# One fused pass per expert for the weighted values, and a later place for the second gate's bounds

**Profiler page.** How to read it: one execution, slowest core, us unless ns; L and a number is a source line. 1 busy time by engine, 2 the same in 40 slices (tenths; PEclk the granted TensorE clock), 3 DMA queues, 4 the chain that set the end, 5 groups by cost and what they waited for, 6 DMA issues and landing times.

```text
span 214.7 us, 3633 instructions; the slowest of 8 cores (209.9 to 214.7 us)
## 1 busy us (share of the span) xinstructions
PE 196.3 (91%) x1196; PEld 170.2 (79%) x1196; DVE 155.3 (72%) x301; ACT 139.3 (65%) x303; POOL 126.3 (59%) x76
## 2 busy tenths in 40 slices
PE   7399899897999998999999999997989999599994
PEld 2157678696998987997988899765889989499993
DVE  2679699869976699678667978577875579933544
ACT  3472687985798988868878778867465465344230
POOL 0066538874989998987769930006359499366000
PEclk9889999999999999999999999999999999979999
DMA  6999920898003004019200000000503537200001
GB/s 144 275 310 332 303 97 3 216 319 288 12 0 101 0 6 191 0 31 280 86 3 0 2 3 0 0 3 0 221 0 105 198 140 246 91 34 0 3 0 49
DMA packets 6498, 21.96 MB, mean 102 GB/s; under 512 B 848, under 2 KB 1360, under 8 KB 6480
## 3 DMA queue, kind: packets, MB, share of 16 engines
q1 hardware_dynamic: 6480, 21.73, 31.7%
HBM read 21.46 MB, written 0.26 MB: 101 GB/s over the span
## 4 chain that ended last, share of the span: by engine, by line
PE 45%; DVE 16%; DMA 13%; POOL 9%; issue 6%; ACT 6%; SPq 3%; ACTq 0%; DVEq 0%; POOLq 0%
PE PS L377 12%; PE PS L378 11%; PE PS L379 11%; DMA raw_v<-wv 7%; DMA raw_d<-wd 6%; PE PS L454 5%; POOL gu_lo L1108 4%; PE PS L440 3%; DVE sinx L905 3%; DVE sinx L904 2%; POOL rot_f L1135 2%; ACT prob L678 2%; POOL rot_lo L1108 2%; PE PS L575 2%; DVE o_lo L887 1%
## 5 line engine op out<-in xcount | busy, mean ns | idle before, releaser
L1108 POOL TENSOR_TENSOR gu_lo<-raw_gu,gu_hi 128x768 fp32r<-128x768 f32 x16 | 31.2, 1966 | 22.9 <-ACT gu_hi L612 22.9
L1108 POOL TENSOR_TENSOR rot_lo<-rot_f,rot_hi 128x768 fp32r<-128x768 f32 x14 | 25.8, 1843 | 16.8 <-ACT rot_hi L612 16.8
L1135 POOL TENSOR_TENSOR rot_f<-cosx,sinx 128x768 f32<-128x768 f32 x14 | 28.9, 2063 | 3.8 <-DVE sinx L905 3.7
L678 ACT ACTIVATE prob<-PS,negmax 128x512 f32<-128x512 f32 (+1 forms) x32 | 18.4, 578 | 14.6 <-DVE negmax L912 14.5
L901 DVE TENSOR_TENSOR cosx<-PS,rope_sb 128x768 f32<-128x768 f32 x16 | 15.3, 957 | 14.6 <-PE PS L379 14.4
L1108 POOL TENSOR_TENSOR qk_lo<-raw_qk,qk_hi 128x512 fp32r<-128x512 f32 x16 | 21.8, 1362 | 2.6 <-ACT qk_hi L612 2.5
L1045 DVE TENSOR_TENSOR hv<-PS,sil 128x384 f32<-128x384 f32 x16 | 8.8, 554 | 19.5 <-PE PS L379 17.1
L377 PE MATMUL PS<-h_hi,qk_hi 128*128 128x512 f32 (+1 forms) x64 | 22.0, 344 | 0.6 <-DVE sinx L905 0.4
L454 PE MATMUL PS<-probT,vals 128*128 128x256 f32 (+3 forms) x120 | 20.2, 311 | 2.5 <-ACT prob L678 2.5
L377 PE MATMUL PS<-gu_hi,h_hi 128*128 128x384 f32 x64 | 22.3, 348 | 0.1
L1108 POOL TENSOR_TENSOR d_lo<-raw_d,d_hi 128x768 fp32r<-128x768 f32 x8 | 14.7, 1839 | 12.7 <-ACT d_hi L612 12.7
(11 more groups left out here) (123 smaller groups left out, 579.6 us busy)
## 6 DMA issues: line engine op xcount, KB each, us to landing
raw_gu<-wgu SPq DMA_DIRECT2D x8, 768.0 KB, 6.9
raw_qk<-wqk SPq DMA_DIRECT2D x8, 512.0 KB, 5.0
raw_d<-wd SPq DMA_DIRECT2D x8, 384.0 KB, 6.1
raw_v<-wv SPq DMA_DIRECT2D x4, 512.0 KB, 10.4
raw_o<-wo SPq DMA_DIRECT2D x4, 512.0 KB, 10.5
wcols_sb<-wcols SPq DMA_DIRECT2D x2, 512.0 KB, 9.3
rope_sb<-rope SPq DMA_DIRECT2D x1, 768.0 KB, 13.6
xn<-x SPq DMA_DIRECT2D x2, 256.0 KB, 4.2
```

The source lines that it names most:

```text
L678: nc.scalar.activation(prob[:, t, 0:KEYS[t]], PS[:, BK_S[t], 0:KEYS[t]], ACT.Exp, bias=negmax[:, m % 2, t:t + 1], scale=-1.0, accum_out=ro ...
L1108: return nc.gpsimd.tensor_tensor(dst, src, hi.bitcast(F32), ALU.subtract)
L1135: nc.gpsimd.tensor_tensor(rot_f[:, :], cosx[:, :], sinx[:, :], ALU.add).then_inc(rotated, 1)
```

**Starting point.**

- time, median of 3 runs: 215.26 us (215.12 to 216.01)
- span of the profiled execution (slowest core): 214.7 us
- spans of the 8 cores: 209.9 to 214.7 us
- busy share PE / DVE / ACT / POOL: 91% / 72% / 65% / 59%
- `times_up`, 16 operations: 8.8 us, mean 554 ns
- `weigh`, 16 operations: 15.2 us, mean 948 ns

**Task.**

```python
gb = (2 * (gb >= 0) - 1) * jnp.maximum(jnp.abs(gb), 0.25)
# experts: E = 32, K = 8 of them per token, H = 256, I = 96
rw, sel = jax.lax.top_k(softmax(x @ router_w.T), K)
rw = rw / jnp.sum(rw, axis=-1, keepdims=True)
for e in range(E):
    w_e = jnp.sum(jnp.where(sel == e, rw, 0), axis=-1)
    h = silu(x @ w_gate[e]) * (x @ w_up[e])
    acc = acc + h @ w_down[e] * w_e[:, None]
return x + gb * acc
```

**Change tried.** From step 2 on, `times_up` and `weigh` are replaced by `times_up_weighed`: four operations of 96 columns, one per expert, each (up x token weight) x silu, done in the step itself. TensorE waits for its semaphore before the transposes. `bound_gate(1)` moves from step 8 to step 14.

```diff
+UNFUSED = 2
...
             def turn_hv(s):
-                pe.wait_ge(hv_weighed, s + 1)
+                if s < UNFUSED:
+                    pe.wait_ge(hv_weighed, s + 1)
+                else:
+                    pe.wait_ge(hv_done, s + 1)
...
+            def times_up_weighed(s):
+                g, t = divmod(s, QT)
+                dve.wait_ge(u_done, s + 1)
+                dve.wait_ge(sil_done, s + 1)
+                reach(dve, hv_turned, s - HV + 1)
+                for e in range(GE):
+                    cols = slice(e * I, (e + 1) * I)
+                    last = nc.vector.scalar_tensor_tensor(hv[:, s % HV, cols], PS[:, BK_UP[s % 2], cols],
+                                                          w_tok[:, t, g * GE + e:g * GE + e + 1], sil[:, s % 2, cols],
+                                                          ALU.mult, ALU.mult)
+                last.then_inc(hv_done, 1)
...
             for s in range(STEPS + 2):
                 if s == 1:
                     weigh(0)
-                if 0 < s < STEPS:
+                if 0 < s < UNFUSED:
                     times_up(s)
-                if 1 < s <= STEPS:
+                elif UNFUSED <= s < STEPS:
+                    times_up_weighed(s)
+                if 1 < s <= UNFUSED:
                     weigh(s - 1)
                 if s >= 2:
                     hv_low(s - 2)
-                if s == STEPS // 2:
+                if s == STEPS - 2:
                     bound_gate(1)
```

**After the run.** The kernel now needs 1.4% less time.

The kernel after took 212.85 us (median of 4 runs, 212.01 to 213.35), the kernel before on the same occasion 215.19 us; the ratio is 0.986, with a 95% interval of 0.981 to 0.991. It is faster, by 2.3 us between the two medians and by 3.0 us by the ratio, whose interval means 1.9 to 4.0 us. All times and ratios here are of comparable executions, those in which no die ran at a lower clock and that lie within 1.5% of the kernel's fastest.

What follows compares the result with a forecast made beforehand. The prediction took TensorE to set the pace in the expert stage, apart from one gap on core 7: 215.3 - 3.9 = 211.4 us, then 211.2 us with shrinking short gaps on all cores; range 209.8 to 212.7 us.

Steps and rivals of the forecast that it cites:

- 3.9 us: Expert stage on core 7, taken as slowest: expected saving, 2.4 us of TensorE gap plus 1.45 us of slow matmuls.
- The gap of 2.4 us goes, and the half clock behind it.: TensorE at 184 to 191 us: 2.4 us idle vanishes, and 1.45 us lost to clock 0.76 behind it returns.
- A fused step is weighed a whole step earlier, so the transposes have no late partner.: Expert steps: weighing follows its own up projection, so TensorE's transposes no longer wait for a late weighing (2.15 us long).
- The fused operations themselves bring nothing on the path: VectorE in expert steps: replacing product and weighing by fused operations was claimed to save no time on the path.
- about 0.2 us for 96 columns, 0.8 for four: Estimated VectorE time of fused operations, from 0.56 us for 384 columns; before, 0.55 + 0.55 to 2.15 us.
- The gate moves to where VectorE idles and GpSimd has finished.: Second gate's four operations go where VectorE idles about 2 us a step and GpSimd has finished.
- the tail: Last step of the expert stage: stays bound by TensorE's order, so it gains nothing.
- 215.3 - 3.9 = 211.4 us.: Whole kernel: time before, 215.3 us, less the 3.9 us expected on core 7, gives 211.4 us.
- cannot fall much below: Floor for the slowest core: cores 0 and 5 end at 210.5 and 210.3 us, unless they gain as well.
- The further 0.2 us for short gaps on all cores: All cores: a little shrinking of short gaps, taking the sum from 211.4 to 211.2 us.

**Why the forecast direction and place were right, and 3.9 us was too much.**

**Main cause.** VectorE was overloaded in one place. Steps 8 and 9 of the expert stage, with the bounding of the second gate between them, kept VectorE busy for 9.8 us on the slowest core (177.05 to 186.84 us), while TensorE needs 7.0 us for two steps. TensorE ran dry for 2.4 us and then ran at half clock for a while. In the kernel before, on core 7, these are VectorE's first and last operation of the stretch and TensorE's late one:

```profile
177.05 0.56 DVE L1045 TENSOR_TENSOR hv<-PS,sil 128x384 f32<-128x384 f32 x1 [1.44 <-PE PS L379]
...
186.30 0.54 DVE L1083 TENSOR_TENSOR hvT_lo<-PS,hvT_hi 128x384 fp32r<-128x384 f32 x1
```

```profile
186.43 0.55 PE L575 MATMUL PS<-id_f,hv 128*128 128x128 f32 x3 [2.41 <-DVE hv L1079]
```

The length of this stretch accounts for the loss on nearly every core. Four kernels with the gate's bounds in step 8 were profiled on eight cores each: the kernel before, the one with the fused pass, and two unfused ones with the weighing moved into its own step, behind or ahead of the low part. On 21 of these 32 cores the clock did not fall behind the stretch, and on 20 of the 21 TensorE's two steps (by the starts of ScalarE's high part behind the transposes) lasted as long as VectorE's stretch plus 0.01 to 0.05 us, for stretches from 7.3 to 9.6 us (on the last, 0.27 us more). On the other 11 they lasted 1.5 to 1.6 us longer, which is the price of the half clock.

With the gate's bounds alone moved to step 14, the two steps are back at 7.0 us on all cores, and the kernel takes 0.990 (0.986 to 0.994) of the time before, against 0.986 (0.981 to 0.991) for the full change. With the fused pass alone VectorE's stretch shrinks to 7.3 us, TensorE loses 0.36 us, and the ratio is 0.990 (0.985 to 0.994). Each half is nearly enough, so the two don't add up.

**"The gap of 2.4 us goes, and the half clock behind it."** Right. On the slowest core steps 8 and 9 took 11.3 us and take 7.0, 4.3 us less where the forecast had 3.9: by the stretch, 2.8 us for the gap instead of 2.4, and 1.5 us for the half clock, near the 1.45 us of the forecast. A further 0.5 us went at steps 4 to 6 (11.0 for 10.5 us); the kernel with only the gate moved showed 0.7 us like it on two cores behind a load that came 3 us late, so whether this part belongs to the change stays open.

**"A fused step is weighed a whole step earlier, so the transposes have no late partner."** The reason was wrong, though the gap did go. With product and weighing kept as two operations, but the weighing moved into its own step, the kernel took 1.002 (0.995 to 1.008) of the time before: TensorE waited 2.0 to 2.5 us for the low part of the values instead, which stood behind them. With the low part put ahead of the weighing it still waited 0.9 to 2.5 us. What fusing brings is a shorter stretch: 0.99 us a step in place of 0.56 + up to 2.15 us. The fused operation reads PSUM, one SBUF tensor and a scalar column; its 56 instances took 304 to 321 ns each on every core, with GpSimd at work or not. The weighing had both tensors in SBUF. Over the seven profiled executions 280 weighings overlapped no GpSimd instruction and took 0.54 to 0.56 us; 280 overlapped one and took 0.55 to 2.19 us. It is the same with the gate's four operations: 127 without such an overlap took 0.28 to 0.43 us, 97 with one up to 2.08 us. The Trainium skill, "SBUF — State Buffer", section "Who interferes with whom", states that a VectorE instruction with two SBUF inputs contends with a GpSimd instruction that reads SBUF, and one with at most one SBUF input (outside the two-port modes) does not; the durations of the fused operation and of the weighing agree. Two of the gate's four operations read one SBUF tensor only and were stretched as well, to 1.9 us; no run here separates why.

**"The fused operations themselves bring nothing on the path", "about 0.2 us for 96 columns, 0.8 for four".** The size was somewhat low: four take 0.99 us. With the gate moved as well, VectorE waits up to 2.0 us before each step, and it costs nothing. But with the gate's bounds left in step 8 the shorter operations are on the path: they alone bring the stretch to 7.3 us and the kernel to 0.990 of its time.

**"The gate moves to where VectorE idles and GpSimd has finished."** Right: 4.3 us of gate work became 1.4 us, with 0.78 us to spare, and the last two steps kept their length within 0.05 us, as the forecast had it for the tail.

**"215.3 - 3.9 = 211.4 us."** This is the step that failed. Measured were 212.85 us, just above the stated range of 209.8 to 212.7 us, beside 215.19 us for the kernel before on that occasion (215.26 x 0.986 = 212.2 us would lie inside it). The forecast took the loss of one core in one execution off the median time of the slowest of eight cores over several, and put the spread of the cores at nothing.

The two figures don't belong together. In each of the 67 executions with both on record, the time is 1.7 to 1.9 us above the span of the slowest core. So a slowest core of about 213.5 us stands behind 215.3 us (an estimate), and not one of 214.7 us, which is at the upper end: 20 comparable executions had a median of 213.95 us, and only two of them reached 214.7 us (two of 214.9 and 215.4 us lie outside the 20). In the same way 211.4 us asks for a slowest core of 209.6 us, which is below the 210.3 and 210.5 us of cores 0 and 5. The forecast named that floor ("cannot fall much below") but compared a time with spans and gave it no price.

That the total was not further off is in part luck. An expert stage without any loss lasts 59.9 us; on core 7 it lasted 64.8 us. Taking off each core's excess leaves spans of 208.4 to 209.9 us in that execution, so about 211.7 us of time (an estimate): the base was 1.2 us too low for it and the loss 1.0 us too small. The further 0.2 us for short gaps on all cores was no gain either, as the other cores' gaps don't shorten the slowest one.

What came in its place is the spread. In the execution of before the last core entered the expert stage at 146.9 us; in the six other profiled ones it was 147.1 to 148.4 us, though no kernel differs from the others up to there. After the change the last core entered at 147.8 us and ended at 210.7 us. Three of eight cores ran the start of the stage at a mean clock of 0.58 to 0.63, which made their stage 61.5 in place of 59.9 us, and one of them, entering at 146.5 us, became the slowest with 211.1 us. In this pair of executions the later entry thus has 0.8 us and the lower clock 0.4 us of the 1.2 us between 209.9 and 211.1 us.

**How much each has in general** is not settled. Of the four executions after the change the slowest core had the lower mean clock, 0.973, in two (211.1 and 211.5 us) and not in the others (211.0 and 210.2 us). With four idle matmuls in the wait ahead of the stage no core had it, and the slowest was still at 211.0 us, as it had entered the stage at 148.0 us. The spread of the cores at the stage's entry is therefore enough by itself for a slowest core of 211 us; the lower clock may add some tenths of a microsecond on top, in some executions.

**What to carry to other kernels.**

Where a queue that is short of work on average starves another engine at one place, add up what it has to do between two hand-overs there and compare it with the consumer's time for the same steps: here 9.8 against 7.0 us, and the difference is what the other engine loses, before any fall of its clock. Taking one-off work out of that stretch is as good as making the repeated work cheaper, and after one of them the other is worth nearly nothing; changing only the order within an overloaded stretch just renames the wait. And with a metric of the slowest of several cores, take the base and the losses from the same executions, and subtract from every core its own loss, in more than one execution where there are any. Within one execution the slowest core's own gain is an upper bound for that of the maximum, since another core can become the slowest.

**What the runs showed of the hardware.**

The wait near the start of the expert stage (TensorE idle for 1.0 us, for the second tile's norm) is there before and after, on every core. Yet what followed differed: in the profiled execution before the change none of eight cores had a lower clock behind it, after the change three had. In four more kernels that differ only in the later steps it was none (fused pass alone), one (gate moved alone), none and one of eight (the two with the weighing in its own step), so nothing shows that the change brings it. The lines for 148 to 152 us of core 7 and core 4 after the change, the first with and the second without it:

```profile
core 7: us, PE busy (x) PEld busy (x) DVE busy (x) ACT busy (x) POOL busy (x), PEclk, DMA share, GB/s
148.00:152.00 4.00, 4.00 (x19) 4.00 (x18) 1.25 (x4) 1.33 (x3) 0.00 (x0) 0.62 0.80 294
...
core 4: us, PE busy (x) PEld busy (x) DVE busy (x) ACT busy (x) POOL busy (x), PEclk, DMA share, GB/s
148.00:152.00 4.00, 3.03 (x20) 2.71 (x19) 2.35 (x4) 1.96 (x5) 1.17 (x1) 1.00 0.26 63
```

At full clock a 384-column matmul starts every 0.17 to 0.18 us, in the slow stretch every 0.32 us, which is about the ratio of the two levels, 2.4 and 1.2 GHz. The same program with the same idle time thus draws 0 or 1.6 us (a stage of 59.9 or 61.5 us), core by core and run by run, and this alone moves a core's span by 0.7%. At the end of the overloaded stretch it was much the same: behind a TensorE wait of 2.0 to 2.5 us the clock fell on 11 of 15 cores, at 1.5 to 1.6 us each, and behind one of 0.9 to 1.9 us on none of nine. The Trainium skill, "TensorE: Matmul & The Clock Gate", section "Part 1: The HAM clock gate", says that the clock gate's phase is not tied to the kernel's start, so the same kernel can meet it differently from run to run; the spread here agrees with that.
